# Layer 1's bias add, relu, scale, split and pooling at other banks of the step, and two small products with one tensor operand

### Which function is being tuned?

```python
def _cin_layer(xi, x0, W, b):
    Fi, F0 = (xi.shape[1], x0.shape[1])
    Wr = W.reshape(Fi, F0, -1)
    out = jnp.einsum('nie,nje,ijo->noe', xi, x0, Wr) + b[None, :, None]
    return jax.nn.relu(out)
...
x0 = inputs                       # e, (512, 48, 32)
xs = [x0]
for W, b in ((W1, b1), (W2, b2), (W3, b3)):
    xs.append(_cin_layer(xs[-1], x0, W, b))
return jnp.concatenate(xs, axis=1).sum(axis=-1)
...
h = jnp.concatenate([z, dense_ctx], axis=1)
h = jnp.maximum(h @ W_top1 + b_top1, 0.0)
h = jnp.maximum(h @ W_top2 + b_top2, 0.0)
y = h @ W_top3
```

### What does the change do?

The bias add of layer 1 (`pre1`) goes from bank 5 to bank 3 on VectorE, the relu from bank 6 to bank 4 on ScalarE, the scale from bank 9 to 7, the high part and the columns from bank 10 to 8, the low part and the pooling (`over_e(0, ...)`) from bank 12 to 9. Layer 3's pooling goes from bank 7 to 11. The square of layer 1's unit (`x0_unit`) goes from VectorE to ScalarE, as an activation, and x0's high part there from bank 8 to 10. The product `mpw` takes `wpow` as a scalar per partition and not as a second tensor.

```diff
--- before.py
+++ after.py
@@ -510,6 +510,13 @@
                 wait(act, s_x0t, t)
                 nc.scalar.activation(x0hl[:, :, 0:F], xs0[:], ACT.Copy).then_inc(s_x0hi, 2)
 
+            def x0_unit(t):
+
+
+                wait(act, s_x0, t * 2 + 3)
+                wait(act, s_pre[0], t)
+                nc.scalar.activation(msq[:], mp0[:], ACT.Square).then_inc(s_msq, 2)
+
             def save_x0(t):
                 wait(act, s_x0t, t + 1)
                 wait(act, s_zt, t * 3)
@@ -559,11 +566,13 @@
                         save_x0(t0)
                     if n == 6 and active(t3):
                         save_x(1, t3)
-                    if n == 6 and active(t1):
+                    if n == 4 and active(t1):
                         relu(0, t1)
-                    if n == 8 and parity == 0 and active(v + 4):
+                    if n == 6 and parity == 1 and active(v + 3):
+                        x0_unit(v + 3)
+                    if n == 10 and parity == 0 and active(v + 4):
                         x0_hi(v + 4)
-                    if n == 10 and active(t1):
+                    if n == 8 and active(t1):
                         hi_part(0, t1)
                         columns(0, t1, parity)
                     if n in PAIRS_AT and active(t0):
@@ -653,17 +662,13 @@
                     nc.vector.tensor_scalar(mx0[:, 1, :], mx0[:, 0, :], TINY0, HALF_RANGE, ALU.max, ALU.mult).then_inc(s, 1)
                 elif i == 2:
                     wait(dve, s, done + 2)
+                    wait(dve, s_msq, t)
                     nc.vector.tensor_scalar(mp0[:].bitcast(u32), mx0[:, 1, :].bitcast(u32), EXPONENT, None,
                                             ALU.bitwise_and).then_inc(s, 1)
                 else:
                     wait(dve, s, done + 3)
                     wait(dve, s_xs0, t)
                     nc.vector.reciprocal(sc0[:], mp0[:]).then_inc(s, 1)
-
-            def x0_unit(t):
-
-                wait(dve, s_x0, t * 2 + 3)
-                nc.vector.tensor_tensor(msq[:], mp0[:], mp0[:], ALU.mult).then_inc(s_msq, 2)
 
             def fma(layer, t, q, parity):
 
@@ -724,7 +729,7 @@
                     nc.vector.reciprocal(sc[l][:], mp[l][:]).then_inc(s, 1)
                 else:
                     wait(dve, s_xc[l], t)
-                    nc.vector.tensor_tensor(mpw[l][:], mp[l][:], wpow[:], ALU.mult).then_inc(s, 1)
+                    nc.vector.tensor_scalar(mpw[l][:], mp[l][:], wpow[:], None, ALU.mult).then_inc(s, 1)
 
             def lo_part(l, t):
                 wait(dve, s_hi[l], t + 1)
@@ -760,19 +765,17 @@
                                 merge(1, t3 - 1, 0)
                             if k == 2:
                                 merge(1, t3 - 1, 1)
-                        if n == 5 and k == 3 and active(t1):
+                        if n == 3 and k == 3 and active(t1):
                             pre1(t1, parity)
-                        if n == 7 and k == 0 and active(t3 - 1):
-                            over_e(2, t3 - 1)
-                        if n == 7 and k == 3 and parity == 1 and active(v + 3):
-                            x0_unit(v + 3)
+                        if n == 7 and active(t1):
+                            scale(0, t1, k)
                         if n == 9 and active(t1):
-                            scale(0, t1, k)
-                        if n == 12 and active(t1):
                             if k == 1:
                                 lo_part(0, t1)
                             if k == 3:
                                 over_e(0, t1)
+                        if n == 11 and k == 0 and active(t3 - 1):
+                            over_e(2, t3 - 1)
                         if n == 16 and active(t2):
                             if k == 1:
                                 merge(0, t2, 0)
```

### Where does the old version spend its time?

How to read it: one execution, slowest core, us unless ns; L and a number is a source line. 1 busy time by engine, 2 the same in 40 slices (tenths; PEclk the granted TensorE clock), 3 DMA queues, 4 the chain that set the end, 5 groups by cost and what they waited for, 6 DMA issues and landing times.

```text
span 2643.3 us, 68465 instructions
## 1 busy us (share of the span) xinstructions
PE 2448.0 (93%) x13789; PEld 1356.8 (51%) x13789; DVE 2326.6 (88%) x9306; ACT 2038.6 (77%) x7502; POOL 2016.2 (76%) x2008
## 2 busy tenths in 40 slices
PE   1699999999999999999999999999999999999998
PEld 0355555555555555555555555555555555555553
DVE  4489999999999999899999999999999999999996
ACT  1478878878788788788787887887888878878875
POOL 7488888777778888777778888877777777777774
PEclk6799999999999999999999999999999999999999
DMA  4000000000000000000000000000000000000000
GB/s 156 3 4 2 3 3 2 0 0 0 0 1 3 3 2 2 1 0 0 0 0 2 3 2 3 2 0 0 0 0 0 0 0 0 0 0 0 0 1 1
DMA packets 11038, 13.21 MB, mean 5 GB/s; under 512 B 5460, under 2 KB 9175, under 8 KB 11000
## 3 DMA queue, kind: packets, MB, share of 16 engines
q1 hardware_dynamic: 4856, 9.68, 1.1%
q0 software_dynamic: 6144, 3.16, 0.9%
HBM read 12.82 MB, written 0.00 MB: 5 GB/s over the span
## 4 chain that ended last, share of the span: by engine, by line
PE 66%; DVE 18%; issue 9%; DVEq 2%; ACT 0%
PE y L398 51%; PE m L381 11%; DVE acc L686 10%; PE m L372 3%; DVE pooled L739 2%; DVEq L86 2%; DVE acc L680 2%; DVE ends L686 1%; DVEq L739 1%; DVE mpw L727 1%; DVE lo L732 1%; DVE acc L682 0%; DVE mp L719 0%; DVE tot L715 0%; PE m L389 0%
## 5 line engine op out<-in xcount | busy, mean ns | idle before, releaser
L398 PE MATMUL y<-whi,xT 128*128 128x512 f16 x6144 | 2026.9, 380 | 3.8 <-DVE acc L686 3.2
L505 ACT ACTIVATE work<-y,xc 128x128 f32<-128x128 f32 x5632 | 1600.9, 386 | 432.8 <-PE y L398 417.9
L686 DVE SCALAR_TENSOR_TENSOR acc<-y,xc,acc 128x128 f32<-128x128 f32 x5632 | 1694.1, 341 | 208.7 <-PE y L398 205.3
L283 POOL TENSOR_TENSOR part<-part,work 128x512 f32<-128x512 f32 x896 | 1138.2, 1270 | 337.6 <-ACT work L505 288.8
L398 PE MATMUL y<-wlo,xT 128*128 128x512 f16 x3072 | 1165.5, 379 | 0.0
L398 PEld LDWEIGHTS y<-whi,xT 128*128 128x128 f16 x6144 | 601.6, 98 | 583.9 <-DVE acc L686 8.5
L381 PEld LDWEIGHTS m<-wsq,work 128*128 128x128 f32 x2560 | 389.1, 193 | 92.9 <-issue 1.4
L398 PEld LDWEIGHTS y<-wlo,xT 128*128 128x128 f16 x3072 | 301.0, 98 | 204.9 <-issue 0.6
L279 POOL TENSOR_TENSOR part<-work 128x512 f32<-128x512 f32 x256 | 325.8, 1273 | 102.6 <-ACT work L505 100.9
L381 PE MATMUL m<-wsq,work 128*128 128x128 f32 x2560 | 391.5, 276 | 0.4 <-ACT work L523 0.4
L372 PE MATMUL m<-x0T,sel 96*128 96x128 f16 x1280 | 136.8, 221 | 110.9 <-DVE pooled L739 108.8
(11 more groups left out here) (88 smaller groups left out, 1270.0 us busy)
## 6 DMA issues: line engine op xcount, KB each, us to landing
emb<-tbl,ids_sb POOLq DMA_INDIRECT x192, 2.4
xx<-w SPq DMA_DIRECT2D x4, 768.0 KB, 9.3
work<-w SPq DMA_DIRECT2D x4, 768.0 KB, 15.3
wt_sb<-W_top SPq DMA_DIRECT2D x1, 768.0 KB
w1s<-w_pair SPq DMA_DIRECT2D x1, 640.0 KB
w1b<-w_pair_t SPq DMA_DIRECT2D x1, 640.0 KB
wt_sb<-W_top SPq DMA_DIRECT2D x1, 512.0 KB
sel<-select SPq DMA_DIRECT2D x1, 240.0 KB
```

Source lines behind the costliest of these rows:

```text
L283: pool.tensor_tensor(a[:], a[:], p[:, m, :], ALU.add).then_inc(s, 1)
L398: ins = nc.tensor.matmul(dst[:], xT[layer][:, a, :], w[layer][:, cols], start=i == 0, stop=i == 2)
L505: nc.scalar.activation(prods[layer][:, a, k * P:(k + 1) * P], bank[:, k * P:(k + 1) * P], ACT.Copy, scale=xc[layer][:, parity, j:j + 1]).t ...
L686: ins = nc.vector.scalar_tensor_tensor(dst, y, col, mine, ALU.mult, ALU.add)
```

### How fast was the old version?

| what | value |
|---|---|
| time, median of 3 runs | 2644.53 us (2643.16 to 2645.55) |
| the profiled execution: its time, its span | 2645.17 us, 2643.3 us |
| PE busy | 2448.0 us (93%) |
| DVE (VectorE) busy | 2326.6 us (88%) |
| ACT (ScalarE) busy | 2038.6 us (77%) |
| POOL (GpSimd) busy | 2016.2 us (76%) |
| from 1000 to 2000 us: PE, DVE, ACT, POOL busy | 956.54, 910.59, 802.76, 784.17 us |

### Faster or slower?

New time over old: 0.9563, so faster.

The changed kernel takes 2529.01 us (2528.23 to 2530.13, 4 runs) against 2644.76 us before (2643.16 to 2645.55, 4 runs). The ratio is 0.9563, with a 95% interval of 0.9547 to 0.958: 115.75 us less.

A forecast was written before the change was run, and what follows sets the result against it. TensorE was taken to set the pace, idling for layer 1's pooling on VectorE. Removing that wait gave 2644.5 - 108.8 = 2535.7 us; some 4 us of possible ring-bank waits made it 2540 us, range 2529 to 2566.

The forecast's parts named there:

- The wait goes entirely: TensorE before the second pair sums (bank 16): its 108.8 us wait for layer 1's pooling on VectorE should vanish.
- three banks of VectorE's work no longer ahead of it: Layer 1's pooling, moved from bank 12 to 9: estimated 2.5 to 3 us earlier, near 1517.3, before TensorE's 1519.5.
- The bias add and the relu find room: Bias add runs near 1512.1 in VectorE's 1.06 us gap, ending before bank 5 (1512.81); relu fits behind bank 4's products.
- a danger: Banks 3 and 4: VectorE and ScalarE stall, TensorE loses 1.0 us a step, not 0.85; near 2664 us, slower 0.03.
- VectorE's busy time: VectorE's work per step drops from about 18.1 to 17 us, so it can follow TensorE's 18.8.
- The price of the lighter products: VectorE ahead of the pooling: mpw from 597 to 142 ns, two a step giving back about 0.9 us.
- The sum: Whole kernel: 2644.5 less 108.8 gives 2535.7, plus some 4 us of ring-bank waits, 2540 us.
- The new waits for ring banks: TensorE, with less slack, may wait at ring banks: some 4 us added to the total.

### Why was the prediction right, and where it was off?

**The main cause.** Before, TensorE stopped about once per tile for layer 1's pooling on VectorE; the profile shows 108.8 us of idle time for it. TensorE had about 6.7 us between handing over bank 5 and needing the pooling's result, and VectorE's list of work in between took about 7.5. Moving the pooling and the work ahead of it to earlier banks, with the lighter products, makes that list 4.6 us. The moves alone, with the small products as slow as before, took the kernel from 2642.71 to 2535.73 us (the list then took 4.6 to 5.6 us); the whole change took it from 2644.76 to 2529.01. So the moves by themselves give 107 of the 116 us. The products alone gave 76 us, by shortening the same list to 6.87 us; the two gains are largely the same one and do not add. With the low part and the pooling alone put back at bank 12, TensorE stopped 124 times again and the kernel took 2562.62 us.

**The wait goes entirely.** Right: 2.7 us were left of 108.8. The pooling was forecast 2.5 to 3 us earlier; counted from bank 5's first product on VectorE it came 2.9 us earlier (4.36 us after it, against 7.26). The reason given, three banks of VectorE's work no longer ahead of it, counted one too many: from bank 12 to bank 9 the pooling passes the eight products of banks 11 and 12, and bank 10 is ScalarE's. At 0.26 us from one product to the next these make about 2.1 us (an estimate from the timeline of the step before); the rest came from the lighter products, and from the bias add and layer 3's pooling, which left the list too.

**The bias add and the relu find room.** Right: the forecast saw a danger that the two, moved ahead of layer 1's last product, would hold up their engines and so TensorE, and that did not come. The bias add waited about 0.26 us for layer 1's last product, ended at 1524.16, and bank 5 arrived at 1524.54. VectorE's busy time fell to 17.0 us a step (910.25 us in 1000, at 18.69 us a step), as forecast; by the same reckoning it was 17.9 before (910.59 at 19.62), where the forecast had 18.1.

**The price of the lighter products.** The forecast took mpw, the small product with wpow, as 597 ns of work and set 142 in its place; the new form takes 202, so two a step gave 0.79 us and not 0.9. What it did not see is that the 597 were mostly a wait for GpSimd's additions (141 to 1028 ns; all 245 of them above 300 ns ended within 0.03 us of a GpSimd instruction). That this is worth much by itself showed when mpw alone was changed: 50.26 us.

**The sum.** Here the forecast was off, and its 2540 us was 11 too many: the time came out at the very low edge of the range, 2529. Two terms were mis-sized, in opposite directions. The wait was taken to be worth the idle time that the profile shows for it, 108.8 us; it was worth about 125. The new waits for ring banks were allowed 4 us; they cost about 9.5.

First the wait. The idle of TensorE fell by 99.7 us (2643.3 - 2448.0 = 195.3 before, 2527.1 - 2431.5 = 95.6 after), and its busy time by 16.5 us, though it runs the same 13,789 matmuls. A profile counts each of the large matmuls as busy for 0.38 us, while in a row they start 0.216 us apart; at a stop, the last one's tail overlaps nothing and is counted as busy in full. The two timelines show it at one spot: the pair sums follow the start of the matmul ahead of them after 0.22 us in the kernel after (1531.06 - 1530.84), and after 1.28 us before, where the pair sums started at 1520.40 with 0.90 us of idle time ahead of them. This is the row of the matmul ahead of them:

```profile
1519.12 0.38 PE L398 MATMUL y<-whi,xT 128*128 128x512 f16 x1
```

So this stop cost 1.06 us (1520.40 - 1519.12 - 0.22), where the profile showed 0.90. The whole trace bears this out. The matmuls stand in the same order in every kernel, so their starts can be compared one by one. From the large matmul to the pair sums behind it, TensorE spent 124.8 us less in the kernel after than before, where the idle time at these places had been 104.4 us; the other 4.4 of the 108.8 us are two waits in the first steps, at other places. With the moves alone it was the same 124.8.

Where the stops only became shorter, each keeps its tail, and the time fell by what the idle time said: 50.3 us for 50.1 with the operand of mpw alone changed, 75.8 for 76.1 with both small products alone, 80.1 for 80.7 with the whole change but for layer 1's low part and pooling.

Then the ring banks. Counted from start to start, 9.5 us came back at one place in the kernel after: behind the transposes of x0 (L359), where the next large matmul waited 33 times for a bank that VectorE was still emptying. The idle time of the profile shows 4.0 of the 9.5. One such place:

```profile
1517.81 0.22 PE L359 MATMUL m<-eye,x0hl 128*96 128x128 f16 x1
...
1518.13 0.10 PEld L398 LDWEIGHTS y<-whi,xT 128*128 128x128 f16 x1 [0.41 <-DVE acc L691]
1518.13 0.39 PE L398 MATMUL y<-whi,xT 128*128 128x512 f16 x1
```

The large matmul starts 0.32 us behind the transposes, where 0.06 is usual. The two terms nearly close the sum: 124.8 less 9.5 is 115.3, and 115.75 was measured.

With the moves alone, 107 us and not 116 were gained, because more came back at the ring banks: 17.0 us from start to start (7.6 behind layer 1's products, 5.1 between large matmuls, 4.3 behind the transposes of x0), while VectorE was 93% busy. The waits of TensorE's weight loads for the ring, 300 to 2400 us, with the moves alone (us, times, longest):

```profile
PEld y L398 <- DVE acc L686: 46.7, 163, 0.6
```

and in the kernel after:

```profile
PEld y L398 <- DVE acc L691: 17.6, 61, 0.8
```

### What carries over to other kernels?

When one engine stops at a fixed place in each step, measure the list of work between the point where it hands over and the point where it needs the answer, and compare that with its own time between the two; the stop is the difference, and shortening the list and moving the answer forward in it buy the same microseconds only once. A stop of TensorE that goes away is worth its idle time in the profile and a little more, the tail of the matmul ahead of it (here 124.8 us for 104.4); one that is only shortened is worth what its idle time falls by. Count from start to start, as short stops can also hide in a busy time. An instruction whose time spreads from 141 to 1028 ns for the same 128 numbers may be waiting for somebody: look at what ends with it.

### What did the runs show of the hardware that was not expected?

A VectorE product of two SBUF tensors of one number per partition took 141 to 1028 ns while GpSimd added 128x512 tensors of 1.27 us each, and 253 of 256 such products ended 14 to 21 ns after a GpSimd instruction did; the other three, of 141 to 153 ns, began while GpSimd stood still. The same product with one tensor read as a scalar per partition took 194 to 209 ns beside the same additions. VectorE's sum of a tensor in PSUM and one in SBUF (L695 before) was even too, over all 256 of them in the kernel before:

```profile
L695 DVE TENSOR_TENSOR msum<-ends,psum x256: 274/281/292, 109.3 to 2619.0; 128x128 f32<-128x128 f32 x128
```
